# Four engines, each with its own order of steps, in a three-stage decoder layer

### Which function is being tuned?

```python
x = x + attn(layernorm(x))                  # a: phi(q), phi(k), causal scores, y = num / den, y @ w_proj.T
x = x + xattn(layernorm(x), ctx, ctx)       # b
x = x + ffn(layernorm(x))                   # c

# b
q_prob, k_prob = prob(q), prob(k)           # tanh, then scaled to sum 1
sid = (q_prob - k_prob) @ (log(q_prob) - log(k_prob)).T
attn_feat = softmax(-sid / 16) @ v
f = (v - attn_feat) @ W_diff.T + b_diff + q
out = layernorm(gelu(layernorm(f) @ W1.T + b1) @ W2.T + b2 + f)

# c
idx = top_k(x @ w_router, 128)              # 128 of 256 tokens
h = rmsnorm(x[idx]); att = causal_softmax_attention(h @ W_qkv.T, 16 heads)
h2 = rmsnorm(x[idx] + att @ W_out.T)
x[idx] += att @ W_out.T + (silu(h2 @ W1.T) * (h2 @ W2.T)) @ W3.T
```

### What was edited?

The global list becomes four lists, one for each engine, and `rounds` takes the engine's name and walks that engine's list. A list may begin at another point of the round; the steps that come before that point then carry one `+` less or more. `RAMP_ORDER` could give single rounds of their own an order, and is empty. The list positions at which weights are split (`c_w...`) and at which extra matmuls keep the clock up (`WARM_AT`) stay, but that `a_qout` as a place for weights is now `c_wa`, which stands near the end of the round. No step's instructions change.

Cut down to each engine, the order differs so (the list is a cycle; only neighbours that change are named):

- TensorE: `a_den` before `a_state`; `b_up_2` before `b_down_0`; `b_up_3` before `c_score`; `b_v` before `c_etp_3`; `a_tp` behind `c_dtp`.
- ScalarE: `c_ob` behind `a_kput`; `b_gelu_0`, `b_ghi_0` before `c_qkput`; `a_yhi` before `b_ghi_2`; `c_dbc`, `c_dput` before `a_thi` and `b_tanhk`; `c_h2hi`, `a_qout`, `b_vput` before `c_h2sq`; `a_kout` behind `b_rput`.
- VectorE: `c_gtlo_1` before `b_fmean`; `c_hsc` before `a_sput`; `c_y` up to before `b_fnormed`; `c_keep` up to behind `a_dinv`; `a_ylo`, `a_normed` before `b_glo_2` and `c_max_0`; `b_glo_3` before `c_max_3`; `c_normed` before `c_h2lo`; `c_rscore` before `b_diff`; `b_vq` from before `c_rank` to behind `c_sel`; `b_ratio` behind `c_idxput`; `c_gate_0` before `a_phi_q`, `c_gate_1` before `a_phi_k`; `c_gtlo_0` before `a_kq`.
- GpSimd: `c_rms1` before `c_h2rms`; `c_hx` and `c_pick` before `c_obs`; `b_fb2` from before `b_frstd` to behind `a_rstd`.

```diff
--- before.py
+++ after.py
@@ -41,30 +41,59 @@
 
 
 
-ORDER = """
-c_w2 b_frstd+ c_gthi_0++ c_gtlo_0++ c_ob+ b_fput+ b_fmean+ c_gthi_1++ a_kput+ a_sput+ b_fd+ c_gtlo_1++ c_hsc+
-a_mask+ c_ff_0++ a_state+ b_fnormed+ a_den+ c_w6 a_dput+ c_ff_1++ a_scput_0+ a_scput_1+ b_hlo+ a_scput_2+
-a_scput_3+ c_w8 c_ht+ a_score_0+ c_hput+ b_htp+ a_mean b_hhi+ a_scput_4+ c_qkput+ c_qk+ b_up_0+ c_w4
-a_score_1+ a_scput_5+ a_scput_6+ b_gelu_0+ c_v+ a_att_0+ b_up_1+ a_scput_7+ a_att_1+ b_down_0+ c_w1 c_vput+
-b_ghi_0+ b_glo_0+ b_up_2+ c_score+ b_gelu_1+ c_y++ b_up_3+ c_put++ b_ghi_1+ a_dinv+ c_w7 b_glo_1+ b_gelu_2+
-a_y+ a_rstd b_glo_2+ a_proj+ c_max_0+ c_w3 b_rstd c_max_1+ b_ghi_2+ b_qb a_yhi+ b_gelu_3+ b_down_1+ b_orstd+
-b_down_2+ a_ylo+ c_max_2+ a_normed c_w0 c_etp_0+ b_down_3+ c_exp_0+ c_rstd a_done+ c_h2rms+ b_mean c_etp_1+
-b_ghi_3+ c_exp_1+ c_max_3+ c_w9 c_etp_2+ c_exp_2+ a_tp c_exp_3+ c_etp_3+ b_v c_dtp+ c_rms1 b_glo_3+ c_etput_0+
-c_att+ b_normed b_o+ b_tanhk c_xo+ c_etput_1+ a_thi c_dbc+ b_omean+ a_q c_dinv+ c_dput+ c_etput_2+ c_h2tp+ a_k
-c_w5 c_keep+ c_etput_3+ c_gu_0+ c_sbc a_val b_tanhq b_onormed+ b_done+ c_obs c_h2sq+ c_hx+ c_pick b_vput c_o+
-c_mean a_tlo c_idx c_h2put+ c_h2hi+ b_pnorm c_gu_1+ c_h2lo+ a_qout b_log c_normed b_diff c_rscore b_vq b_dtp
-c_tanh_0+ c_rank a_kout c_sel c_tanh_1+ b_rtp b_ratio b_kept c_idxput b_dput c_gu_2+ b_sid b_fb2 a_phi_q
-b_rput c_gate_0+ a_phi_k c_gtp_0+ a_vput c_gate_1+ a_csum c_gtp_1+ a_kq a_ktp b_sexp
-""".split()
+ORDER = {
+    "PE": """
+c_gtp_0++ c_gtp_1++ a_ktp+ b_fd+ c_ff_0++ a_den+ c_w2 a_state+ c_ff_1++ c_ht+ a_score_0+ c_w6 b_htp+ c_qk+ b_up_0+
+a_score_1+ c_w8 c_w4 c_v+ a_att_0+ b_up_1+ a_att_1+ b_up_2+ b_down_0+ b_up_3+ c_score+ a_proj+ b_down_1+ b_down_2+
+c_etp_0+ b_down_3+ c_etp_1+ c_w1 c_etp_2+ b_v c_etp_3+ c_dtp+ a_tp c_att+ c_xo+ a_q c_h2tp+ c_w7 a_k c_gu_0+ c_w3
+c_sbc a_val c_idx c_gu_1+ c_w0 c_w9 b_dtp b_rtp c_w5 c_gu_2+ b_sid c_wa
+""",
+    "ACT": """
+c_gthi_1++ c_w2 a_mask+ a_kput+ c_ob+ a_dput+ c_w6 c_hput+ b_hhi+ b_gelu_0+ b_ghi_0+ c_qkput+ c_w8 c_vput+ b_gelu_1+
+b_ghi_1+ c_w4 c_w1 c_w7 b_gelu_2+ a_yhi+ b_ghi_2+ c_w3 b_gelu_3+ c_exp_0+ b_ghi_3+ c_exp_1+ c_exp_2+ c_w0 c_w9
+c_exp_3+ c_dbc+ c_dput+ a_thi b_tanhk b_tanhq c_h2hi+ a_qout b_vput c_h2sq+ b_log c_w5 c_tanh_0+ c_tanh_1+ b_dput
+b_rput a_kout a_vput b_sexp c_wa c_gthi_0+
+""",
+    "DVE": """
+c_w2 b_fput+ c_gtlo_1++ b_fmean+ c_hsc+ c_w6 a_sput+ c_y++ c_w8 b_fnormed+ a_scput_0+ a_scput_1+ b_hlo+ a_scput_2+
+a_scput_3+ a_mean a_scput_4+ c_w4 a_scput_5+ c_w1 a_scput_6+ a_scput_7+ b_glo_0+ a_dinv+ c_keep+ a_y+ b_glo_1+ c_w7
+a_ylo+ a_normed b_glo_2+ c_max_0+ c_max_1+ c_w3 a_done+ c_max_2+ b_mean b_glo_3+ c_max_3+ c_etput_0+ b_normed b_o+
+c_etput_1+ b_omean+ c_dinv+ c_etput_2+ c_etput_3+ c_w0 b_onormed+ b_done+ c_o+ c_mean a_tlo c_h2put+ b_pnorm c_normed
+c_h2lo+ c_rscore b_diff c_rank c_sel b_vq c_idxput b_ratio c_w9 c_gate_0+ c_w5 a_phi_q c_gate_1+ a_phi_k a_csum
+c_gtlo_0+ a_kq c_wa
+""",
+    "POOL": """
+b_qb+ b_orstd++ c_rstd+ c_rms1+ c_h2rms++ c_hx++ c_pick+ c_obs+ b_kept+ b_frstd+ c_put++ a_rstd b_fb2+ b_rstd
+""",
+}
 SKEW = {"a": 0, "b": 1, "c": 2}
-STEPS = [(name.rstrip("+"), SKEW[name[0]] + name.count("+")) for name in ORDER]
-
-
-FIRST = STEPS[0][0]
-WEIGHTS_AT = {(0, "c_w0"): 2, (0, "a_qout"): 1, (0, "c_w1"): 1, (1, "c_w2"): 1, (1, "c_w3"): 1, (1, "c_w4"): 2, (1, "c_w5"): 1, (1, "c_w6"): 1, (1, "c_w7"): 1, (1, "c_w8"): 1, (1, "c_w9"): 1}
-WARM_AT = {(0, 'a_q'): 2, (0, 'a_ktp'): 3, (1, 'a_state'): 3, (1, 'a_score_0'): 1, (1, 'a_score_1'): 5, (1, 'a_att_0'): 3, (1, 'a_proj'): 9, (1, 'b_rtp'): 2, (1, 'b_sid'): 1, (2, 'a_score_0'): 1, (2, 'b_htp'): 1, (2, 'b_up_0'): 2, (2, 'a_att_0'): 1, (2, 'b_up_3'): 1, (2, 'c_sbc'): 3, (2, 'b_sid'): 1, (3, 'c_ht'): 2, (16, 'c_etp_3'): 1, (16, 'c_gu_0'): 1, (16, 'c_idx'): 3, (17, 'b_htp'): 1, (17, 'b_up_1'): 2, (17, 'c_etp_0'): 1, (17, 'c_etp_2'): 1, (17, 'c_etp_3'): 1, (17, 'c_xo'): 1, (17, 'c_idx'): 2, (18, 'c_ht'): 6, (18, 'c_score'): 1, (18, 'c_etp_0'): 4, (18, 'c_etp_1'): 1, (18, 'c_etp_2'): 1, (18, 'c_etp_3'): 1}
+STEPS = {eng: [(name.rstrip("+"), SKEW[name[0]] + name.count("+")) for name in order.split()]
+         for eng, order in ORDER.items()}
+
+
+RAMP_ORDER = {
+    "PE": {
+    },
+    "ACT": {
+    },
+    "DVE": {
+    },
+    "POOL": {
+    },
+}
+OWN = {eng: {i: [(name, dict(STEPS[eng])[name]) for name in order.split()] for i, order in orders.items()}
+       for eng, orders in RAMP_ORDER.items()}
...
-def rounds(eng, steps, weights=None, warm=None):
+def rounds(eng, engine, steps, weights=None, warm=None):
+    order, own = STEPS[engine], OWN[engine]
 
 
     def one(i, outside=True):
-        for name, skew in STEPS:
+        for name, skew in (own.get(i, order) if outside else order):
...
-            rounds(pool, named(a_rstd_, b_rstd_, b_kept_, b_qb_, b_frstd_, b_fb2_, b_orstd_, c_rstd_,
+            rounds(pool, "POOL", named(a_rstd_, b_rstd_, b_kept_, b_qb_, b_frstd_, b_fb2_, b_orstd_, c_rstd_,
...
```

More of the change, by code:

```diff
@@ new lines @@
+""",
+}
+SKEW = {"a": 0, "b": 1, "c": 2}
+STEPS = {eng: [(name.rstrip("+"), SKEW[name[0]] + name.count("+")) for name in order.split()]
[12 more added lines that the diff above has]
+       for eng, orders in RAMP_ORDER.items()}
+WEIGHTS_AT = {(0, "c_w0"): 2, (0, "c_wa"): 1, (0, "c_w1"): 1, (1, "c_w2"): 1, (1, "c_w3"): 1, (1, "c_w4"): 2, (1,
+    "c_w5"): 1, (1, "c_w6"): 1, (1, "c_w7"): 1, (1, "c_w8"): 1, (1, "c_w9"): 1}
@@ L66 @@
+WARM_AT = {(0, "a_ktp"): 3, (0, "a_q"): 2, (1, "a_att_0"): 3, (1, "a_proj"): 9, (1, "a_score_0"): 1, (1, "a_score_1"):
+    5, (1, "a_state"): 3, (1, "b_rtp"): 2, (1, "b_sid"): 1, (2, "a_att_0"): 1, (2, "a_score_0"): 1, (2, "b_htp"): 1,
[3 rows of a table added]
+    "c_etp_3"): 1, (18, "c_ht"): 6, (18, "c_score"): 1}
 WARM_START = 14
-FILL = 1 + max(skew for _, skew in STEPS)
+FILL = 1 + max(skew for steps in STEPS.values() for _, skew in steps)
 class Signal:
@@ L760, in _ @@
             act_e.wait_ge(const_in.sem, 16)
-            rounds(act_e, named(a_thi_, a_qout_, a_kout_, a_vput_, a_kput_, a_mask_, a_dput_, a_yhi_, b_vput_, b_tanhk_, b_tanhq_, b_log_,
+            rounds(act_e, "ACT", named(a_thi_, a_qout_, a_kout_, a_vput_, a_kput_, a_mask_, a_dput_, a_yhi_, b_vput_, b_tanhk_, b_tanhq_, b_log_,
                                 b_dput_, b_rput_, b_sexp_, b_hhi_, c_ob_, c_hput_, c_qkput_, c_vput_, c_dbc_, c_dput_, c_h2sq_, c_h2hi_)
@@ L1104, in _ @@
             dve.wait_ge(const_in.sem, 16)
-            rounds(dve, named(a_mean_, a_normed_, a_tlo_, a_phi_q_, a_phi_k_, a_sput_, a_csum_, a_kq_, a_dinv_, a_y_, a_ylo_,
+            rounds(dve, "DVE", named(a_mean_, a_normed_, a_tlo_, a_phi_q_, a_phi_k_, a_sput_, a_csum_, a_kq_, a_dinv_, a_y_, a_ylo_,
                               a_done_, b_mean_, b_normed_, b_pnorm_, b_vq_, b_diff_, b_ratio_, b_fput_,
@@ L1522, in _ @@
             pe.wait_ge(const_in.sem, 16)
-            rounds(pe, named(a_tp_, a_q_, a_k_, a_val_, a_ktp_, a_state_, a_den_, a_proj_, b_v_, b_dtp_, b_rtp_, b_sid_, b_fd_, b_htp_, c_sbc_, c_idx_, c_ht_, c_qk_, c_v_, c_score_, c_att_, c_dtp_, c_xo_, c_h2tp_, c_gu_0_,
+            rounds(pe, "PE", named(a_tp_, a_q_, a_k_, a_val_, a_ktp_, a_state_, a_den_, a_proj_, b_v_, b_dtp_, b_rtp_, b_sid_, b_fd_, b_htp_, c_sbc_, c_idx_, c_ht_, c_qk_, c_v_, c_score_, c_att_, c_dtp_, c_xo_, c_h2tp_, c_gu_0_,
                              c_gu_1_, c_gu_2_)
```

### Where does the old version spend its time?

One profiled execution on the slowest core, in us unless ns is written; L12 is line 12 of the kernel. 1 busy time (PEld: TensorE's weight loads), 2 busy tenths in 40 slices (PEclk: granted clock), 3 DMA queues, 4 the chain that ended last, 5 costly groups with the idle time before them and its releaser, 6 DMA issues.

```text
span 886.5 us, 21236 instructions
## 1 busy us (share of the span) xinstructions
PE 810.7 (91%) x7219; PEld 699.5 (79%) x7219; DVE 724.2 (82%) x1689; ACT 560.2 (63%) x1518; POOL 276.6 (31%) x443
## 2 busy tenths in 40 slices
PE   7778799999999999999999999999999999988875
PEld 4567678888888888888898888888898888867644
DVE  4777789898988989898998989898998989784642
ACT  3463548577676758577666758577667758575541
POOL 0021514234251524234251514333251514233211
PEclk8899999999999999999999999999999999999999
DMA  8310111202020110102020111202020111101010
GB/s 295 101 42 25 48 50 37 61 19 84 18 83 6 47 53 36 59 18 83 18 83 6 55 45 36 65 12 83 18 83 6 59 41 36 55 2 49 8 54 7
DMA packets 31223, 44.02 MB, mean 50 GB/s; under 512 B 2512, under 2 KB 23120, under 8 KB 31184
## 3 DMA queue, kind: packets, MB, share of 16 engines
q1 hardware_dynamic: 27696, 32.93, 10.9%
q0 software_dynamic: 2048, 6.30, 2.4%
q10 hardware_dynamic: 1440, 4.28, 1.5%
HBM read 28.81 MB, written 14.70 MB: 49 GB/s over the span
## 4 chain that ended last, share of the span: by engine, by line
PE 56%; DVE 16%; ACT 15%; issue 8%; DMA 2%; POOL 2%; SPq 1%; DVEq 0%; ACTq 0%; POOLq 0%
PE bank L1131 14%; ACT w_raw_or_stage_c L721 9%; PE bank L1235 4%; PE bank L1253 4%; PE bank L1315 3%; PE bank L1509 3%; PE bank L1390 3%; PE bank L1323 3%; PE bank L1139 3%; PE bank L1293 3%; PE bank L1147 3%; ACT L721 2%; PE bank L1415 2%; DVE prob L915 2%; PE bank L1435 2%
## 5 line engine op out<-in xcount | busy, mean ns | idle before, releaser
L676 ACT ACTIVATE prob<-bank,b_folded 128x256 f32<-128x256 f32 x128 | 53.7, 471 | 99.9 <-PE bank L1131 99.7
L870 DVE TENSOR_TENSOR a_s<-bank,const 128x512 f32<-128x512 f32 x112 | 72.6, 685 | 47.5 <-PE bank L1235 25.8
L721 ACT ACTIVATE w_raw_or_stage_c<-bank,c_nmax 128x128 f32<-128x128 f32 x256 | 90.2, 403 | 3.2 <-DVE c_nmax L1044 3.0
L538 POOL DMA_INDIRECT out<-w_raw_or_stage_c,row_of_slot_out x16 | 17.3, 1081 | 182.1 <-DVE w_raw_or_stage_c L1098 182.1
L721 ACT ACTIVATION_READ_ACCUMULATOR w_raw_or_stage_c<-bank,c_nmax 128x1 f32 x256 | 62.0, 242 | 0.0
L787 DVE TENSOR_TENSOR b_s_lo<-prob,b_s_hi 128x512 fp32r<-128x512 f32 x64 | 43.2, 675 | 21.0 <-ACT b_s_hi L563 21.0
L1426 PE MATMUL bank<-const,w_raw_or_stage_c 128*128 128x128 f32 x256 | 40.3, 280 | 16.6 <-ACT w_raw_or_stage_c L721 16.6
L860 DVE RECIPROCAL a_e<-a_e 128x512 f32<-128x512 f32 x16 | 53.5, 3342 | 0.0
L1426 PEld LDWEIGHTS bank<-const,w_raw_or_stage_c 128*128 128x128 f32 x256 | 28.0, 140 | 26.1 <-ACT w_raw_or_stage_c L721 16.9
L1131 PE MATMUL bank<-b_s_hi,w_mlp_hi 128*128 128x256 f32 x256 | 45.1, 298 | 2.5 <-ACT prob L676 1.4
L1044 DVE TENSOR_REDUCE c_nmax<-bank 128x4 f32<-128x512 f32 x64 | 41.7, 677 | 6.4 <-PE bank L1415 6.4
(11 more groups left out here) (256 smaller groups left out, 2698.7 us busy)
## 6 DMA issues: line engine op xcount, KB each, us to landing
token_rows<-norm_x_rms SPq DMA_DIRECT2D x16, 513.0 KB, 3.9
x_in<-in_x SPq DMA_DIRECT2D x16, 256.0 KB, 3.4
x<-in_x SPq DMA_DIRECT2D x16, 256.0 KB, 2.8
qc<-in_ctx SPq DMA_DIRECT2D x16, 256.0 KB, 2.7
b_f<-in_ctx_t SPq DMA_DIRECT2D x16, 256.0 KB, 2.9
out<-w_raw_or_stage_c SPq DMA_DIRECT2D x16, 256.0 KB, 2.2
w_raw_or_stage_c<-in_w ACTq DMA_DIRECT2D x4, 512.0 KB, 5.8
w_raw_or_stage_c<-in_w_gu ACTq DMA_DIRECT2D x4, 341.0 KB, 3.1
```

The costliest lines, as they stand in the source:

```text
L676: act_in(prob[:, 2 * (j % 2) + n, :], b0[:, n * T:(n + 1) * T], ACT.Gelu, bias=b1p[:, f:f + 1]).then_inc(b_gelu.sem, 1)
L721: act_in(c_e[g % 2][:, j * R:(j + 1) * R], C_SCORES[g][:, j * R:(j + 1) * R], ACT.Exp, bias=c_nmax[:, n:n + 1], accum_out=c_den[:, head:he ...
L870: tt(heads(A_MASKED[t][n][:, :]), heads(A_SCORES[n][:, :]), tri.unsqueeze(1).broadcast_to([P, 4, P]), ALU.mult).then_inc(a_scput.sem, 1)
```

### What were the times without the change?

| | before |
|---|---|
| median of 3 runs | 887.1 us (886.79 to 887.36) |
| profiled execution's span | 886.5 us |
| TensorE busy | 810.7 us, 91% |
| VectorE busy | 724.2 us, 82% |
| ScalarE busy | 560.2 us, 63% |
| GpSimd busy | 276.6 us, 31% |
| chain that ended last | TensorE 56%, VectorE 16%, ScalarE 15%, issue 8%, DMA 2%, GpSimd 2% |
| one round in steady state | 49.67 us |
| granted TensorE clock, 40 slices | 0.8 in the first two, 0.9 or more in the rest |

### What was predicted before the run?

The prediction took TensorE, busy 91% of the span, and stalls in each 49.67 us round as the bound. It summed 887 - 6 - 3 - 1 + 2 + 1 to 880 us, range 866 to 894 us.

### Did it help?

New time over old: 0.9838, so faster.

| | before | after |
|---|---|---|
| median, timed side by side | 887.23 us (4 runs, 886.79 to 887.44) | 872.94 us (4 runs, 871.88 to 873.34) |
| ratio, 95% interval | | 0.9838 (0.9826 to 0.9851) |
| profiled execution's span | 886.5 us | 871.5 us |
| TensorE / VectorE / ScalarE / GpSimd busy | 810.7 / 724.2 / 560.2 / 276.6 us | 806.3 / 727.8 / 562.0 / 252.1 us |

What follows compares the result with a forecast made beforehand.

Steps and rivals of the forecast that it cites:

- the weight split of the first round: First round: the weights of `a_qout` are split later, charged as a cost of about 1 us.
- The selection: Value bias moved behind token selection on VectorE: selection up to 0.7 us earlier, about 6 of TensorE's 7.4 us wait regained.
- The attention transposes: TensorE's transposes wait 16.6 us for the exponentials; `b_v` before the last of them fills a gap, 3 us gained.
- GpSimd's `b_frstd`: On GpSimd, behind one long addition instead of two; VectorE's normalisation waits 7.1 us for it, mostly off the chain: 1 us gained.
- `b_up_3` ahead of `c_score`: On TensorE, 1.63 us goes before 1.08 us, so row maxima and ScalarE exponentials may start later: 2 us charged.
- the way to 900 us: Softmax limits its part; later scores delay it in 16 rounds, adding 17 us against 4 us gain; slower overall: chance 0.32.

### Why the time fell by 14.3 us, and what the prediction had wrong

880 us was forecast, in a range of 866 to 894, with faster the likeliest; 872.94 us was measured. The direction held and the reasons mostly did not, so that the time lies in the range is in good part luck. The forecast took the gain from stalls inside the full rounds. There, in the eleven rounds in which all three stages are at work, only 0.96 us were gained, 49.69 us a round before and 49.60 after; expected were 10 us saved and 2 lost. The gain lies at the two ends of the run, and its largest single part comes from the one item of the start that the forecast had charged as a cost.

**The main cause: the weight split of the first round.** The forecast said that splitting the fourth weight later in the first round costs about 1 us. This step failed, in sign too. Each engine works through its list in order, and the split ahead of `a_qout` made ScalarE wait 6.55 us for transfers, up to 17.84 us, while stage a's exponentials stood behind it. TensorE had made the input of the first of them by 14.33 us; it started at 20.30 us, and starts at 12.38 us in the changed kernel. With the split moved alone, the old orders kept, the kernel took 881.76 us against 887.41 (ratio 0.9930, 0.9907 to 0.9953), 5.7 us. With it put back into the changed kernel, the time was 880.35 us against 872.94: 7.4 us of the 14.3, of which the trace has 6.2 us ahead of stage c's first step `c_rstd`, and 1.6 us behind the last one, where TensorE's mean granted clock was 0.83 in one stretch of 10 us. So the place of the split is worth 5.7 to 7.4 us, near half of the gain. The forecast read only the long sums of waits, which many rounds make up; this one is 6.5 us in one single piece.

TensorE's clock at the start does not explain it. In the first 20 us its mean was 0.83 before and 0.97 in the changed kernel, but also 0.98 in a kernel in which only GpSimd's list was new, and that one reached its first `c_rstd` 0.6 us earlier than the kernel before, where the changed kernel did so 6.65 us earlier.

**The selection, 6 us expected.** The forecast took the value bias, 0.69 us on VectorE, from between the router score and the ranking, and expected the token selection and TensorE that much earlier in each round. The bias did move, but TensorE's weight load that waits for the selection still waits 6.9 us instead of 7.4. Two things stood against it. The ranking reads scores that TensorE spreads first, and already before the change it started as soon as that step was done (at 450.20 us in a round in which the step ended at 450.12 us): the bias had filled a gap that was there without it. And `b_diff`, also 0.69 us, now stands in the same place. Counted from the start of `b_pnorm`, the selection comes after 5.07 us in a full round instead of 5.34.

**The attention transposes, 3 us expected of 16.6.** Their wait fell by 13 us, to 3.6, and mostly not by what the forecast named, `b_v` in the place of `a_tp`. `b_v` stands only ahead of the last of the four groups, which waited 0.23 us in a full round; the third group waited 0.60 us, and `b_v` is not ahead of it. What changed for all is that the exponentials start 0.82 us behind the end of the scores instead of 3.80, while the first transposes come 4.13 us behind that end instead of 5.69. No kernel took `b_v` and the earlier exponentials apart. The gain was given back within the round: stage c's output projection waits 3.8 us more, the last of its gate products 4.6 us more. TensorE's idle time in 594 us of full rounds went from 19.5 to 18.5 us.

**GpSimd's `b_frstd`, 1 us expected and called off the chain for the most part.** VectorE's wait for it did fall, from 7.1 to 2.3 us. But with the new order of the other engines its place is on the path at once: with the addition `b_fb2` put back ahead of it, the kernel took 889.67 us, 16.7 more, in rounds of 50.72 us, and VectorE waited 1.0 us for it in each.

**`b_up_3` ahead of `c_score`, 2 us charged, and the way to 900 us.** The forecast feared that the later scores delay the exponentials. ScalarE's waits for the row maxima did rise, from 3.0 to 8.8 us, but the step failed in sign: `b_gelu_3`, which waited for `b_up_3` and stood ahead of the exponentials, had held them up longer than the scores do now, as the 3.80 and 0.82 us above show. The forecast had named this effect and given it no size. The round did not get longer. The way in which the time does go up is another, which the forecast did not have. The new ScalarE list has its square sum `c_h2sq` late, and GpSimd's old list has `c_h2rms`, which needs it, ahead of `c_rms1`, which does not; it also has `b_fb2` ahead of `b_frstd`. With the new lists on TensorE, ScalarE and VectorE and the weight split as before, but GpSimd's old list, the kernel took 898.88 us (ratio 1.0119, 1.0088 to 1.0150), in rounds of 50.69 us. In the changed kernel the first of these two swaps, undone, gave 891.11 us, in rounds of 50.94 us, and the second the 889.67 us above. GpSimd's new order is thus what lets the other three be as they are; alone, it gave 0.9 us (886.56 us, ratio 0.9985, 0.9970 to 0.9999).

**The other 7 us**, those of the new orders without the weight split: the kernel with the split put back is 7.4 us shorter in the profile than the kernel before. Of that 0.4 us lie ahead of the first `c_rstd`, 2.2 in the next two rounds, while the pipeline still fills, 0.9 in the eleven full rounds, 2.2 in the last rounds, and 1.8 behind the last `c_put`, the store of stage c's last rows. Which swaps give the parts in the filling and draining rounds was not taken apart. The last 1.8 us go with GpSimd's program and nothing else that was varied: the three kernels with its old list end 5.9 to 6.1 us behind their last `c_put`, the five with a new one 4.1 to 4.2 us. In the three an instruction transfer shows about 2 us behind the last data, in the five none; whether that is the cause is open.

GpSimd's busy time fell by 24.5 us for the same instructions, and that by itself is worth nothing here. VectorE's did not fall with it (531.2 us in 594 us of full rounds, 526.1 before), and with GpSimd's list alone the rounds grew by 0.15 us.

### What carries over to other kernels?

When a pipelined kernel's order of steps changes, cut the span at a step that comes once a round and compare filling, full rounds and draining before any sum of waits: a wait that occurs once and lasts 6 us is worth as much as one of 0.4 us in each of 16 rounds, and only the second kind looks large in a chain. An engine that works through a list in order should not meet a wait for a transfer ahead of work that is ready. When a step leaves the place ahead of another, ask what the other waits for besides, and what moves into the gap. Per-engine orders are one design and not four: a step that moves later on one engine may need its readers moved on the others. Here three of the lists cost 11.5 us without the fourth, and gave 7.1 us with it.

### What did the runs show of the hardware?

A small GpSimd operation can take six times its time beside VectorE's work. The operation of 128x2 elements in `c_rms1`, first in the kernel before, then in the changed one (ns min, median, max):

```profile
L493 POOL TENSOR_TENSOR c_ms<-c_mv,c_rs x16: 193/1312/1312, 99.7 to 841.5; 128x2 f32<-128x2 f32 x16
```

```profile
L523 POOL TENSOR_TENSOR c_ms<-c_mv,c_rs x16: 194/213/260, 93.1 to 827.7; 128x2 f32<-128x2 f32 x16
```

Before, it starts at 447.83 us and ends at 449.14 us; VectorE runs a subtraction of two SBUF tensors from 448.06 to 448.75 us and a multiply of two SBUF tensors up to 449.08 us in that time. The other direction shows in the changed kernel with `c_h2rms` put back ahead of `c_rms1`. VectorE's scaling of the fetched rows (128x256) has this row there, against a median of 346 ns in the kernel before:

```profile
L1061 DVE TENSOR_SCALAR c_rden_or_products<-picked_rows x16: 321/1170/1297, 104.0 to 856.7; 128x256 f32<-128x256 f32 x16
```

In one of its rounds GpSimd's addition `b_kept` runs from 408.73 to 410.02 us, and the scaling, which starts behind it at 408.95 us, ends at 410.17 us.

The Trainium skill, page "SBUF — State Buffer", section "Who interferes with whom", says that the two engines share a pair of SBUF ports and that a VectorE instruction with two SBUF inputs contends with a GpSimd instruction that reads SBUF. The 1312 and 213 ns agree with that. It says further that in VectorE's two-port modes, which `tensor_scalar` can enter, whichever of the two engines issues first has the pair for its whole instruction while the other blocks. The end of the scaling 0.15 us behind the end of the addition agrees with that, though no run here shows which mode it ran in.
